# Output stage of a one-core mixture-of-experts block: the shift of a tile one tile later in VectorE's order, with five buffers for residual rows and four for normed rows

## The chip, the core and the metric

The kernel runs on one core of one Trainium2 chip. The metric is the device time in microseconds of one execution. Five engines take part, each with its own instruction queue: TensorE (PE, with PEld for its weight loads), VectorE (DVE), ScalarE (ACT), GpSimd (POOL) and SyncE (SP), which here issues most of the DMAs. Engines wait for each other by semaphores, and the order of the work on each engine is the order in which the code is written.

## The reference

All arithmetic is float32. 64 samples of 36 image patches, a class token and 32 text tokens are embedded to 69 rows of 256 numbers each, 4416 rows in all. Then:

```
h = tokens_and_text(x, txt)                      # 64 x 69 x 256
h = h + attention(layernorm(h))                  # 16 heads, low-rank q and kv; out @ W_o.T
n = layernorm(h)                                 # eps 1e-5, no gain or bias
h = h + moe(n)                                   # 8 experts, top 2 by n @ gate_w.T, softmax over the two
# moe: expert e: (silu(n @ w1[e].T) * (n @ w2[e].T)) @ w3[e].T, weighted by its probability
```

The change lies in the second line's last product, the addition to h, and the layernorm of the third line.

## The kernel before

The rows are held as 35 tiles of 128 (the last three hold 125, 125 and 70 real rows). The program is a sequence of blocks, and between two blocks every engine waits for all the others: `front` (embedding, first layernorm, down projection), `attention`, `output`, and `route_and_experts`. In the last one VectorE picks the top two experts of each row and numbers the slots, TensorE turns that into a list of rows for each expert tile, and then 76 expert tiles of 128 rows run, bound by TensorE, with rows gathered from `normed_rows` in HBM and results added to `out` in HBM.

`output` is the stage of the change. It goes through the N = 35 tiles in a software pipeline. For tile t:

- PE multiplies the attention result by W_o (and by a folded gate) into one of four PSUM banks: `ps_wo` (L927). It may run up to four tiles ahead of DVE's addition.
- DVE adds the residual rows into `h_out` (L939, shown as `store<-ps_wo,rows`, "the add"), takes statistics of them (L954, `stats`), combines these to mean and variance (L945, `mv`, "the aggregate"), and adds eps to the variance (L959, `spread`).
- POOL raises that to the power of -0.5 (L905, `rstd`).
- DVE multiplies minus the mean by rstd (L950, `shift`).
- ACT scales the gate scores (L915) and makes the normed rows `xn2` (L917) from `h_out`, rstd and shift.
- SP stores `h_out` to `out` (L868) and `xn2` to `normed_rows` (L871, and L874 for the last ones), 128 KB each, 128 rows of 1 KB. SP issues them in one fixed order: the store of `h_out` of tile t, then that of `xn2` of tile t - 2, then on to t + 1.

`h_out` and `xn2` are slices of one tensor `store`, so both read as `store` in the trace. There are four `h_out` and three `xn2` buffers. A semaphore for each buffer (`h_stored`, `xn2_stored`) is raised when its store has landed, and the add (L939) waits for the first, the scores (L915) for the second.

The order of DVE is written by hand as steps: step s does the add of tile s, the aggregate of tile s - 1, the shift of tile s - 2, the statistics of tile s, and the spread of tile s - 1.

Of the kernel before, what the change touches and what calls it, by code (L numbers as in the profile page):

```python
# [25 lines left out]
P = 128  # L26
# [10 lines left out]
D = 256  # L37
# [26 lines left out]
EPS = 1e-5  # L64
UNROLL = 8
MASKED = -1e30


def build(nc, patches, txt, w_lin, pos_tiled, offset_tiled, w_down, gamma, beta, w_uq, w_uk, w_uv, w_o, w_o_rows, w12, w3, out):
    fp32 = mybir.dt.float32  # L70
    i32 = mybir.dt.int32
    ALU = mybir.AluOpType
    ACT = mybir.ActivationFunctionType
    AX = mybir.AxisListType

    normed_rows = nc.dram_tensor("normed_rows", [PADDED, D], fp32, kind="Internal").ap()
    prob_rows = nc.dram_tensor("prob_rows", [PADDED, E], fp32, kind="Internal").ap()

    ctx = ExitStack()
    with ctx:  # L80
        def sem(name):
            return ctx.enter_context(nc.semaphore(name))

        def sb(stack, name, shape, dt=fp32):
            return stack.enter_context(nc.sbuf_tensor(name, shape, dt))

        def ps(stack, name, shape, dt=fp32):
# [14 lines left out]
        tie_rank = sb(ctx, "tie_rank", [P, E])  # L102
        tile_no = sb(ctx, "tile_no", [P, TILES])
        place = sb(ctx, "place", [P, P])
        token_f = sb(ctx, "token_f", [P, TOKEN_TILES])
        trash_row = sb(ctx, "trash_row", [P, 1])
        made = sem("route_consts")
        store = sb(ctx, "store", [P, 4 * ROW + 3 * D])
        h_out = [store[:, n * ROW:(n + 1) * ROW] for n in range(4)]
        xn2 = [store[:, 4 * ROW + n * D:4 * ROW + (n + 1) * D] for n in range(3)]  # L110
        h_stored = [sem(f"h_stored{n}") for n in range(4)]
        xn2_stored = [sem(f"xn2_stored{n}") for n in range(3)]

        until_gate(nc, sb, ps, sem, locals())
        route_and_experts(nc, ctx, sb, ps, sem, locals())
# [720 lines left out]
def output(nc, sb, ps, sem, env):  # L836
# [6 lines left out]
    with ExitStack() as ctx:  # L843
        iota_i = sb(ctx, "iota_i", [P, 2 * P + E + TILES + TOKEN_TILES], env["i32"])
        h_out, xn2, h_stored, xn2_stored = (env[n] for n in ("h_out", "xn2", "h_stored", "xn2_stored"))
        stats2 = [sb(ctx, f"stats2{n}", [P, 6]) for n in range(2)]
        mv2 = [sb(ctx, f"mv2{n}", [P, 2]) for n in range(3)]
        spread2 = [sb(ctx, f"spread2{n}", [P, 1]) for n in range(2)]
        rstd2 = [sb(ctx, f"rstd2{n}", [P, 1]) for n in range(3)]
        shift2 = [sb(ctx, f"shift2{n}", [P, 1]) for n in range(2)]  # L850
        ps_wo = [ps(ctx, f"ps_wo{n}", [P, 512])[:, 0:ROW] for n in range(4)]
        wo_done, h_out_ready = sem("wo_done"), sem("h_out_ready")
# [4 lines left out]
        block = ctx.enter_context(nc.Block())  # L857

        def steps(body):
            for s in range(N + 3):  # L860
                body(s, lambda k: 0 <= s - k < N)

        @block.sync
        def _(sp):
            for t in range(N):

                sp.wait_ge(h_out_ready, t + 1)
                sp.dma_start(out[t * P:(t + 1) * P, :], h_out[t % 4][:, 0:D]).then_inc(h_stored[t % 4], 16)  # L868
                if t >= 2:
                    sp.wait_ge(xn2_ready, t - 1)  # L870
                    sp.dma_start(normed_rows[(t - 2) * P:(t - 1) * P, :], xn2[(t - 2) % 3][:, :]).then_inc(xn2_stored[(t - 2) % 3], 16)  # L871
            for t in range(N - 2, N):
                sp.wait_ge(xn2_ready, t + 1)
                sp.dma_start(normed_rows[t * P:(t + 1) * P, :], xn2[t % 3][:, :]).then_inc(xn2_stored[t % 3], 16)  # L874

        @block.gpsimd
        def _(pool):
            made, ones = env["made"], env["ones"]

            parts = [("tie_rank", E, [[-1, E]], E, 0), ("tile_no", TILES, [[1, TILES]], 0, 0),  # L880
                     ("place", P, [[1, P]], 0, 0), ("token_f", N, [[P, N]], 1, 1),
                     ("trash_row", 1, [[0, 1]], PADDED + 1, 1)]
            at = 0
            for name, width, pattern, base, step in parts:
                pool.iota(iota_i[:, at:at + width], pattern=pattern, base=base, channel_multiplier=step).then_inc(made, 1)
                at += width
# [14 lines left out]
            for t in range(N):  # L901
                pool.wait_ge(spread2_done, t + 1)

                after(pool, xn2_ready, t - 2)
                pool.tensor_tensor(rstd2[t % 3][:, :], spread2[t % 2][:, :], minus_half[:, 0:1], ALU.pow).then_inc(rstd2_done, 1)  # L905

        @block.scalar
        def _(act):
            def body(s, active):
                if active(3):  # L910
                    t = s - 3
                    act.wait_ge(shift2_done, t + 1)

                    after(act, xn2_stored[t % 3], 16 * (t // 3))
                    act.activation(scores_all[:, t, :], h_out[t % 4][:, D:ROW], ACT.Copy,  # L915
                                   scale=rstd2[t % 3][:, 0:1]).then_inc(gate_copied, 1)
                    act.activation(xn2[t % 3][:, :], h_out[t % 4][:, 0:D], ACT.Identity, bias=shift2[t % 2][:, 0:1],  # L917
                                   scale=rstd2[t % 3][:, 0:1]).then_inc(xn2_ready, 1)
            steps(body)

        @block.tensor
# [9 lines left out]
        def _(dve):  # L931
            def body(s, active):
                if active(0):
                    dve.wait_ge(wo_done, s + 1)

                    after(dve, h_stored[s % 4], 16 * (s // 4))
                    after(dve, xn2_ready, s - 3)
                    n = real_rows(s)
                    dve.tensor_tensor(h_out[s % 4][0:n, :], ps_wo[s % 4][0:n, :], rows[0:n, s, :],  # L939
                                      ALU.add).then_inc(h_out_ready, 1)  # L940
                if active(1):
                    t = s - 1
                    dve.wait_ge(stats2_done, t + 1)
                    after(dve, shift2_done, t - 2)
                    dve.bn_aggr(mv2[t % 3][:, :], stats2[t % 2][:, :]).then_inc(mv2_done, 1)  # L945
                if active(2):
                    t = s - 2
                    dve.wait_ge(rstd2_done, t + 1)
                    after(dve, xn2_ready, t - 1)
                    dve.scalar_tensor_tensor(shift2[t % 2][:, :], mv2[t % 3][:, 0:1], -1.0, rstd2[t % 3][:, :], ALU.mult,  # L950
                                             ALU.mult).then_inc(shift2_done, 1)
                if active(0):
                    dve.wait_ge(h_out_ready, s + 1)
                    dve.bn_stats(stats2[s % 2][:, :], h_out[s % 4][:, 0:D]).then_inc(stats2_done, 1)  # L954
                if active(1):
                    t = s - 1
                    dve.wait_ge(mv2_done, t + 1)
                    after(dve, rstd2_done, t - 1)
                    dve.tensor_scalar(spread2[t % 2][:, :], mv2[t % 3][:, 1:2], EPS, None, ALU.add).then_inc(spread2_done, 1)  # L959
            steps(body)  # L960


def route_and_experts(nc, outer, sb, ps, sem, env):
# [9 lines left out]
    with ctx:  # L973
# [103 lines left out]
        def _(pool):  # L1077
# [9 lines left out]
            for n in range(3):  # L1087
                pool.wait_ge(env["xn2_stored"][n], 16 * len(range(n, NT, 3)))
# [3 lines left out]
            for n in range(4):  # L1092
                pool.wait_ge(env["h_stored"][n], 16 * len(range(n, NT, 4)))
            pool.wait_ge(probs_stored, 16)

            def body(s, par, active):
# [350 lines left out]
```

## Time and profile before

| | us |
|---|---|
| median of 3 runs (lowest to highest) | 871.18 (870.76 to 873.78) |
| the profiled execution | 870.1 |
| its span, first to last instruction | 868.3 |
| of that, `output` from PE's first product to SP's last issue | 349.3 to 394.9 |
| mean granted TensorE clock over the span | 0.987 of full speed |

Over the span PE is busy for 94%, DVE 50%, ACT 59%, POOL 47%. The chain of work that ended last goes for 51% of the span through PE. Times in the rows further down are in microseconds from the start of the span; the execution's own time is 1.8 us longer than its span.

### The profile page before, as it was taken

How to read it: one execution, taken by the hardware profiler on the slowest of the kernel's cores; microseconds unless marked ns; L12 is line 12 of the kernel's file. 1: busy time of each engine (PE TensorE's matmuls, PEld its weight loads, DVE VectorE, ACT ScalarE, POOL GpSimd, SP SyncE). 2: the span in 40 equal slices, each digit the busy share in tenths (PEclk: the TensorE clock that was granted, in tenths of full speed). 3: DMA queues.
4: the chain of work that ended last, by engine and by line, in shares of the span. 5: the costliest groups of instructions: out<-in, count | busy, mean ns of one | idle time of the engine just before them, and what ended most of it. 6: DMA issues, size and time to landing. Idle time of an engine off the chain costs nothing.

```text
span 868.3 us, 26794 instructions
## 1 busy us (share of the span) xinstructions
PE 817.6 (94%) x9851; PEld 714.4 (82%) x9852; DVE 433.0 (50%) x1332; ACT 508.1 (59%) x1302; POOL 404.8 (47%) x465
## 2 busy tenths in 40 slices
PE   6999989999999998987989999999999999999994
PEld 5999767777777775746989999999999999999994
DVE  3565588788888885787912222222222222222221
ACT  2565468888888887461955555555555555555550
POOL 2343322222222222440056666666666666666653
PEclk9999999999999999998999999999999999999997
DMA  9430103121100000468013333233223323333332
GB/s 313 131 115 13 49 3 113 34 65 35 41 11 17 16 3 3 161 223 336 29 44 51 51 50 49 49 49 49 49 43 49 48 46 48 48 49 49 49 45 25
DMA packets 44088, 57.53 MB, mean 66 GB/s; under 512 B 7744, under 2 KB 37056, under 8 KB 44000
## 3 DMA queue, kind: packets, MB, share of 16 engines
q0 software_dynamic: 17024, 20.25, 14.9%
q1 hardware_dynamic: 24224, 33.70, 11.8%
q10 hardware_dynamic: 2752, 2.37, 0.9%
q8 instruction: 60, 0.98, 0.5%
q14 instruction: 28, 0.23, 0.1%
HBM read 34.60 MB, written 19.41 MB: 62 GB/s over the span
## 4 chain that ended last, share of the span: by engine, by line
PE 51%; DVE 2%; DMA 1%; issue 0%; POOL 0%; POOLq 0%; DVEq 0%
PE ps_h L1366 31%; PE ps_y L1375 15%; PE ps_xt_moe L1356 2%; PE ps_h L1340 1%; PE ps_y L170 1%; DMA out<-y_sb,dest 0%; DMA x_in<-normed_rows,source_i 0%; DVE at_row L1211 0%; POOL out L1126 0%; DVE running L1178 0%; DVE work L1192 0%; DVE slot_f L1193 0%; DVE dense L1219 0%; DVE in_tile L1208 0%; DVE tile_expert L1216 0%
## 5 line engine op out<-in xcount | busy, mean ns | idle before, releaser
L1366 PE MATMUL ps_h<-x_t,w_tile 128*128 128x128 f32 x2432 | 284.0, 275 | 0.0
L1366 PEld LDWEIGHTS ps_h<-x_t,w_tile 128*128 128x128 f32 x2432 | 277.6, 192 | 0.1
L1258 DVE TENSOR_TENSOR hidden_t<-gated,ps_h 128x512 f32<-128x512 f32 x76 | 52.1, 686 | 247.0 <-PE ps_h L1366 247.0
L1302 ACT ACTIVATE w_tile<-W 128x1024 f32 x152 | 152.4, 1049 | 25.6 <-issue 25.5
L1375 PE MATMUL ps_y<-W,hidden_t 128*128 x608 | 143.7, 379 | 0.0
L1126 POOL DMA_INDIRECT out<-y_sb,dest x76 | 123.3, 1622 | 31.1 <-issue 24.2
L1296 ACT ACTIVATE x_t<-ps_xt_moe 128x256 f32<-128x256 f32 x76 | 29.1, 383 | 173.3 <-PE ps_xt_moe L1356 173.3
L1112 POOL DMA_INDIRECT prob_in<-prob_rows,prob_at x76 | 76.9, 1012 | 92.6 <-DVE weight L1267 83.4
L1375 PEld LDWEIGHTS ps_y<-W,hidden_t 128*128 128x128 f32 x608 | 109.8, 190 | 11.8
L610 POOL TENSOR_TENSOR store<-store,inv_sum 128x144 f32<-128x144 f32 (+2 forms) x66 | 44.2, 698 | 120.0 <-DVE inv_sum L823 120.0
L641 ACT ACTIVATE W<-ring 24x384 f32<-24x384 f32 (+2 forms) x192 | 86.1, 481 | 8.9 <-PE ring L736 8.4
L1082 POOL DMA_INDIRECT x_in<-normed_rows,source x74 | 78.6, 1062 | 24.7 <-issue 22.1
L736 PE MATMUL ring<-ident,store 128*24 128x128 f32 (+2 forms) x396 | 62.4, 285 | 9.1 <-ACT W L641 8.2
L627 ACT ACTIVATE g_sb<-ps_gv 128x144 f32<-128x144 f32 x256 | 53.6, 296 | 25.7 <-PE ps_gv L707 25.7
L736 PEld LDWEIGHTS ring<-ident,store 128*24 128x24 f32 (+2 forms) x396 | 34.1, 113 | 28.1 <-ACT W L641 15.3
L501 PE MATMUL ps_emb<-W,W 128*128 128x256 f32 x228 | 54.2, 389 | 0.4 <-DMA W<-patches 0.4
L1271 DVE TENSOR_SCALAR y_sb<-ps_y,weight 128x256 f32<-128x256 f32 x76 | 36.8, 484 | 34.8 <-PE ps_y L1375 26.0
L806 DVE SCALAR_TENSOR_TENSOR masked<-ps_s,blocked 128x846 f32<-128x846 f32 x32 | 33.3, 1039 | 37.2 <-PE ps_s L720 37.2
L705 PE MATMUL ps_gv<-c_t,absorbed 64*128 64x141 f32 x256 | 47.6, 306 | 4.1 <-ACT g_sb L627 3.8
L338 POOL TENSOR_TENSOR rstd<-spread_z,minus_half 128x2 f32<-128x2 f32 x35 | 24.2, 690 | 53.6 <-DVE spread_z L415 53.6
L501 PEld LDWEIGHTS ps_emb<-W,W 128*128 128x128 f32 x228 | 43.2, 197 | 6.0 <-issue 0.7
L705 PEld LDWEIGHTS ps_gv<-c_t,absorbed 64*128 64x128 f32 x256 | 34.2, 186 | 16.9 <-issue 13.5
(176 smaller groups left out, 1379.8 us busy)
## 6 DMA issues: line engine op xcount, KB each, us to landing
W<-w SPq DMA_DIRECT2D x24, 512.0 KB, 5.7
W<-patches SPq DMA_DIRECT2D x19, 384.0 KB, 6.4
out<-store SPq DMA_DIRECT2D x35, 128.0 KB, 1.8
normed_rows<-store SPq DMA_DIRECT2D x35, 128.0 KB, 1.7
c_swap<-c_t SPq DMA_DIRECT2D x32, 69.8 KB, 2.1
rows<-txt ACTq DMA_DIRECT2D x3, 512.0 KB, 19.4
prob_in<-prob_rows,prob_at POOLq DMA_INDIRECT x76, 2.4
out<-y_sb,dest POOLq DMA_INDIRECT x76, 3.8
```

What stands on the lines that cost most here:

```text
L501: mm = pe.matmul(ps_emb[m % 2], patch_sb[m % LOADS][:, k, :], w_lin_sb[:, k, :], start=(k == 0), stop=(k == FK - 1))
L627: last = act.activation(g_sb[s % 2][:, a, :, h:h + 2, :].rearrange("p j h q -> p h j q"), ps_g[k][:, :, a * S:a * S + SLOTS * ROWS].rearra ...
L641: act.activation(p_t[m % 2][0:KEYS[k], at:at + 3 * P], turned_bank(s, r)[0:KEYS[k], 0:3 * P], ACT.Copy).then_inc(pt_copied, 1)
L705: pe.matmul(ps_g[0][:, h, :], absorbed[0:PROJ, 2 * half + h, :], c_t[0:PROJ, b * S:b * S + REACH], start=True, stop=True)
L736: mm = pe.transpose(turned_bank(s, r)[0:KEYS[k], j * P:(j + 1) * P], probs[m % 3][:, o, at:at + KEYS[k]], ident[:, :])
L1082: pool.indirect_dma_start(out=x_in[par][:, :], out_offset=None, in_=normed_rows[:, :], in_offset=bass.IndirectOffsetOnAxis(ap=index, axis= ...
L1112: pool.indirect_dma_start(out=prob_in[par][:, :], out_offset=None, in_=prob_rows[:, :], in_offset=bass.IndirectOffsetOnAxis(ap=prob_at[par ...
L1126: pool.indirect_dma_start(out=out[:, :], out_offset=bass.IndirectOffsetOnAxis(ap=dest[par][:, 0:1], axis=0), in_=y_sb[par][:, :], in_offse ...
L1258: dve.tensor_tensor(hidden_t[1 - par][:, :, :].rearrange("p c t -> p (c t)"), gated[:, :], ps_h[1 - par][:, 1, :], ALU.mult).then_inc(hidd ...
L1302: last = act.activation(w_tile[par][:, k, :], W12[k][:, bass.ds(expert * (2 * HID), 2 * HID)], ACT.Copy)
L1366: mm = pe.matmul(ps_h[1 - par][:, half, c * P:(c + 1) * P], w_tile[1 - par][:, k, half * HID + c * P:half * HID + (c + 1) * P], x_t[1 - pa ...
L1375: mm = pe.matmul(ps_y[par][:, 0:D], hidden_t[par][:, c, :], W3[:, bass.ds(down_expert * (HK * D) + c * D, D)], start=(c == 0), stop=(c == ...
```

## The change

DVE's shift of a tile moves from step t + 2 to step t + 3. What lives longer for that reason gets one more buffer: `h_out` has five (`H_BUFS`), `xn2` four (`X_BUFS`), `mv2` and `rstd2` four each. SP's store of `xn2` comes one tile later in its order: after the store of `h_out` of tile t now follows that of `xn2` of tile t - 3. The number of instructions and of stores is the same, and so is every operation. `store` grows by 2080 bytes in each partition. At the head of the last block POOL waits for four and five store semaphores in place of three and four.

```diff
+H_BUFS, X_BUFS = 5, 4
...
-        store = sb(ctx, "store", [P, 4 * ROW + 3 * D])
+        store = sb(ctx, "store", [P, H_BUFS * ROW + X_BUFS * D])
...
-            for s in range(N + 3):
+            for s in range(N + 4):
...
-                sp.dma_start(out[t * P:(t + 1) * P, :], h_out[t % 4][:, 0:D]).then_inc(h_stored[t % 4], 16)
-                if t >= 2:
-                    sp.wait_ge(xn2_ready, t - 1)
-                    sp.dma_start(normed_rows[(t - 2) * P:(t - 1) * P, :], xn2[(t - 2) % 3][:, :]).then_inc(xn2_stored[(t - 2) % 3], 16)
-            for t in range(N - 2, N):
+                sp.dma_start(out[t * P:(t + 1) * P, :], h_out[t % H_BUFS][:, 0:D]).then_inc(h_stored[t % H_BUFS], 16)
+                if t >= 3:
+                    sp.wait_ge(xn2_ready, t - 2)
+                    sp.dma_start(normed_rows[(t - 3) * P:(t - 2) * P, :],
+                                 xn2[(t - 3) % X_BUFS][:, :]).then_inc(xn2_stored[(t - 3) % X_BUFS], 16)
+            for t in range(N - 3, N):
...
-                after(pool, xn2_ready, t - 2)
-                pool.tensor_tensor(rstd2[t % 3][:, :], spread2[t % 2][:, :], minus_half[:, 0:1], ALU.pow).then_inc(rstd2_done, 1)
+                after(pool, xn2_ready, t - 3)
+                pool.tensor_tensor(rstd2[t % 4][:, :], spread2[t % 2][:, :], minus_half[:, 0:1], ALU.pow).then_inc(rstd2_done, 1)
...
-                    after(dve, h_stored[s % 4], 16 * (s // 4))
-                    after(dve, xn2_ready, s - 3)
+                    after(dve, h_stored[s % H_BUFS], 16 * (s // H_BUFS))
+                    after(dve, xn2_ready, s - H_BUFS + 1)
...
-                    after(dve, shift2_done, t - 2)
-                    dve.bn_aggr(mv2[t % 3][:, :], stats2[t % 2][:, :]).then_inc(mv2_done, 1)
-                if active(2):
-                    t = s - 2
+                    after(dve, shift2_done, t - 3)
+                    dve.bn_aggr(mv2[t % 4][:, :], stats2[t % 2][:, :]).then_inc(mv2_done, 1)
+                if active(3):
+                    t = s - 3
                     dve.wait_ge(rstd2_done, t + 1)
                     after(dve, xn2_ready, t - 1)
```

On VectorE, in the middle of the stage, this is one step and the beginning of the next before the change. The number behind mv2, stats2, rstd2, shift2, spread2 and ps_wo is that of the buffer: mv22 is buffer 2 of mv2.

```order
L939 TENSOR_TENSOR store<-ps_wo1,rows 128x264 [waits xn2_ready,h_stored1,wo_done]
L945 BN_AGGR mv22<-stats20 128x2 [waits shift2_done,stats2_done]
L950 SCALAR_TENSOR_TENSOR shift21<-mv21,rstd21 128x1 [waits xn2_ready,rstd2_done]
L954 BN_STATS stats21<-store 128x6 [waits h_out_ready]
L959 TENSOR_SCALAR spread20<-mv22 128x1 [waits rstd2_done,mv2_done]
L939 TENSOR_TENSOR store<-ps_wo2,rows 128x264 [waits xn2_ready,h_stored2,wo_done]
L945 BN_AGGR mv20<-stats21 128x2 [waits shift2_done,stats2_done]
L950 SCALAR_TENSOR_TENSOR shift20<-mv22,rstd22 128x1 [waits xn2_ready,rstd2_done]
```

In these rows spread20 is made from mv22 near the end of one step, and the shift of the very next step needs the rstd22 that POOL makes of it. After the change the same two steps read so:

```order
L941 TENSOR_TENSOR store<-ps_wo1,rows 128x264 [waits xn2_ready,h_stored4,wo_done]
L947 BN_AGGR mv20<-stats20 128x2 [waits shift2_done,stats2_done]
L952 SCALAR_TENSOR_TENSOR shift20<-mv22,rstd22 128x1 [waits xn2_ready,rstd2_done]
L956 BN_STATS stats21<-store 128x6 [waits h_out_ready]
L961 TENSOR_SCALAR spread20<-mv20 128x1 [waits rstd2_done,mv2_done]
L941 TENSOR_TENSOR store<-ps_wo2,rows 128x264 [waits xn2_ready,h_stored0,wo_done]
L947 BN_AGGR mv21<-stats21 128x2 [waits shift2_done,stats2_done]
L952 SCALAR_TENSOR_TENSOR shift21<-mv23,rstd23 128x1 [waits xn2_ready,rstd2_done]
```

The kinds and their order inside a step are the same. What moved is whose shift stands there: spread20 is made of mv20, and the next step's shift uses mv23 and rstd23, the tile before it, while mv20's own shift comes a step later.

## Rows read from the trace of the kernel before

**Rows 1.** Waits between 350.4 and 394.6: us in total, times, longest.

```profile
DVE shift L950 <- POOL rstd L905: 8.6, 35, 0.7
```

**Rows 2.** Timeline of one steady step: start, duration, engine, line.

```profile
358.22 0.14 DVE L959 TENSOR_SCALAR spread<-mv 128x1 f32<-128x1 f32 x1
358.27 0.42 DVE L939 TENSOR_TENSOR store<-ps_wo,rows 128x264 f32<-128x264 f32 x1
358.43 0.54 POOL L905 TENSOR_TENSOR rstd<-spread,minus_half 128x1 f32<-128x1 f32 x1 [0.66 <-DVE spread L959]
358.61 0.17 DVE L945 BATCH_NORM_AGGREGATE mv<-stats 128x2 f32<-128x6 f32 x1
358.82 0.33 SPq L871 DMA_DIRECT2D normed_rows<-store  x1
359.01 0.16 DVE L950 SCALAR_TENSOR_TENSOR shift<-mv,rstd 128x1 f32<-128x1 f32 x1 [0.23 <-POOL rstd L905]
359.09 0.42 DVE L954 BATCH_NORM_STATS2 stats<-store 128x6 f32<-128x256 f32 x1
359.19 0.43 SPq L868 DMA_DIRECT2D out<-store  x1
...
359.41 0.59 ACT L917 ACTIVATE store<-store,shift,rstd 128x256 f32<-128x256 f32 x1
359.42 0.14 DVE L959 TENSOR_SCALAR spread<-mv 128x1 f32<-128x1 f32 x1
```

**Rows 3.** Timeline at the head of the stage.

```profile
349.26 10.53 PEld L927 LDWEIGHTS ps_wo<-w_o_sb,o_t 128*128 128x128 f32 x48 [1.03 <-issue]
...
350.46 0.43 DVE L939 TENSOR_TENSOR store<-ps_wo,rows 128x264 f32<-128x264 f32 x1 [12.29 <-PE ps_wo L927]
```

**Rows 4.** Timeline of SP's DMA issues (SPq) alone.

```profile
367.60 0.79 SPq L868 DMA_DIRECT2D out<-store  x1
...
368.91 0.67 SPq L868 DMA_DIRECT2D out<-store  x1
...
370.46 0.43 SPq L868 DMA_DIRECT2D out<-store  x1
370.93 0.45 SPq L871 DMA_DIRECT2D normed_rows<-store  x1
371.43 0.46 SPq L868 DMA_DIRECT2D out<-store  x1
...
393.69 1.20 SPq L874 DMA_DIRECT2D normed_rows<-store  x2
...
395.28 6.32 SPq L1070 DMA_DIRECT2D W<-w  x13
```

**Rows 5.** First block: a GpSimd power beside VectorE, and line 434 as a whole.

```profile
42.24 0.69 POOL L338 TENSOR_TENSOR rstd<-spread_z,minus_half 128x2 f32<-128x2 f32 x1 [1.93 <-DVE spread_z L415]
...
42.60 0.17 DVE L429 BATCH_NORM_AGGREGATE mv_h<-stats_h 128x2 f32<-128x6 f32 x1
42.69 0.26 DVE L434 TENSOR_TENSOR cn<-z_sb,rstd 128x128 f32<-128x128 f32 x1
...
L434 DVE TENSOR_TENSOR cn<-z_sb,rstd x35: 254/257/292, 21.7 to 95.3; 128x128 f32<-128x128 f32 x35
```

**Rows 6.** Groups by line and shape in attention: busy us, mean ns.

```profile
L831 DVE TENSOR_TENSOR store<-store,row_max 128x288 f32<-128x288 f32 x22 | 24.4, 1107 | 0.0
...
L831 DVE TENSOR_TENSOR store<-store,row_max 128x414 f32<-128x414 f32 x22 | 12.7, 577 | 0.0
```

**Rows 7.** Windows: us, PE, PEld, DVE, ACT, POOL busy, granted clock, DMA share, GB/s.

```profile
357.00:366.00 9.00, 8.79 (x36) 5.83 (x34) 7.42 (x39) 6.13 (x16) 4.13 (x8) 1.00 0.64 217
...
392.00:395.00 3.00, 0.00 (x0) 0.00 (x0) 0.57 (x5) 2.04 (x5) 1.08 (x2) 0.50 0.52 175
```

**Rows 8.** Landing times of the normed stores between 360 and 372.

```profile
DMA to landing us min/median/max: 1.7/1.7/3.2
```

**Rows 9.** Timeline where the next block begins.

```profile
395.33 4.86 PE L170 MATMUL ps_y<-W,ident 128*128 128x256 f32 x14 [7.82 <-PEq L843]
```

More of the change, by code:

```diff
@@ L107, in build @@
         made = sem("route_consts")
-        store = sb(ctx, "store", [P, 4 * ROW + 3 * D])
[L109 to L112, printed above, removed]
+        store = sb(ctx, "store", [P, H_BUFS * ROW + X_BUFS * D])
+        h_out = [store[:, n * ROW:(n + 1) * ROW] for n in range(H_BUFS)]
+        xn2 = [store[:, H_BUFS * ROW + n * D:H_BUFS * ROW + (n + 1) * D] for n in range(X_BUFS)]
+        h_stored = [sem(f"h_stored{n}") for n in range(H_BUFS)]
+        xn2_stored = [sem(f"xn2_stored{n}") for n in range(X_BUFS)]
         until_gate(nc, sb, ps, sem, locals())
@@ L846, in output @@
         stats2 = [sb(ctx, f"stats2{n}", [P, 6]) for n in range(2)]
-        mv2 = [sb(ctx, f"mv2{n}", [P, 2]) for n in range(3)]
+        mv2 = [sb(ctx, f"mv2{n}", [P, 2]) for n in range(4)]
         spread2 = [sb(ctx, f"spread2{n}", [P, 1]) for n in range(2)]
-        rstd2 = [sb(ctx, f"rstd2{n}", [P, 1]) for n in range(3)]
+        rstd2 = [sb(ctx, f"rstd2{n}", [P, 1]) for n in range(4)]
         shift2 = [sb(ctx, f"shift2{n}", [P, 1]) for n in range(2)]
@@ L867, in _ @@
                 sp.wait_ge(h_out_ready, t + 1)
[L868 to L872 removed]
+                sp.dma_start(out[t * P:(t + 1) * P, :], h_out[t % H_BUFS][:, 0:D]).then_inc(h_stored[t % H_BUFS], 16)
[4 more added lines that the diff above has]
+            for t in range(N - 3, N):
                 sp.wait_ge(xn2_ready, t + 1)
[L874 removed]
+                sp.dma_start(normed_rows[t * P:(t + 1) * P, :], xn2[t % X_BUFS][:, :]).then_inc(xn2_stored[t % X_BUFS], 16)
         @block.gpsimd
@@ L912, in body @@
                     act.wait_ge(shift2_done, t + 1)
[L914 to L918, printed above, removed]
+                    after(act, xn2_stored[t % X_BUFS], 16 * (t // X_BUFS))
+                    act.activation(scores_all[:, t, :], h_out[t % H_BUFS][:, D:ROW], ACT.Copy,
+                                   scale=rstd2[t % 4][:, 0:1]).then_inc(gate_copied, 1)
+                    act.activation(xn2[t % X_BUFS][:, :], h_out[t % H_BUFS][:, 0:D], ACT.Identity, bias=shift2[t % 2][:, 0:1],
+                                   scale=rstd2[t % 4][:, 0:1]).then_inc(xn2_ready, 1)
             steps(body)
@@ L934, in body @@
                     dve.wait_ge(wo_done, s + 1)
-                    after(dve, h_stored[s % 4], 16 * (s // 4))
-                    after(dve, xn2_ready, s - 3)
+                    after(dve, h_stored[s % H_BUFS], 16 * (s // H_BUFS))
+                    after(dve, xn2_ready, s - H_BUFS + 1)
                     n = real_rows(s)
-                    dve.tensor_tensor(h_out[s % 4][0:n, :], ps_wo[s % 4][0:n, :], rows[0:n, s, :],
+                    dve.tensor_tensor(h_out[s % H_BUFS][0:n, :], ps_wo[s % 4][0:n, :], rows[0:n, s, :],
                                       ALU.add).then_inc(h_out_ready, 1)
@@ L943, in body @@
                     dve.wait_ge(stats2_done, t + 1)
-                    after(dve, shift2_done, t - 2)
-                    dve.bn_aggr(mv2[t % 3][:, :], stats2[t % 2][:, :]).then_inc(mv2_done, 1)
-                if active(2):
-                    t = s - 2
+                    after(dve, shift2_done, t - 3)
+                    dve.bn_aggr(mv2[t % 4][:, :], stats2[t % 2][:, :]).then_inc(mv2_done, 1)
+                if active(3):
+                    t = s - 3
                     dve.wait_ge(rstd2_done, t + 1)
                     after(dve, xn2_ready, t - 1)
-                    dve.scalar_tensor_tensor(shift2[t % 2][:, :], mv2[t % 3][:, 0:1], -1.0, rstd2[t % 3][:, :], ALU.mult,
+                    dve.scalar_tensor_tensor(shift2[t % 2][:, :], mv2[t % 4][:, 0:1], -1.0, rstd2[t % 4][:, :], ALU.mult,
                                              ALU.mult).then_inc(shift2_done, 1)
@@ L953, in body @@
                     dve.wait_ge(h_out_ready, s + 1)
-                    dve.bn_stats(stats2[s % 2][:, :], h_out[s % 4][:, 0:D]).then_inc(stats2_done, 1)
+                    dve.bn_stats(stats2[s % 2][:, :], h_out[s % H_BUFS][:, 0:D]).then_inc(stats2_done, 1)
                 if active(1):
@@ L958, in body @@
                     after(dve, rstd2_done, t - 1)
-                    dve.tensor_scalar(spread2[t % 2][:, :], mv2[t % 3][:, 1:2], EPS, None, ALU.add).then_inc(spread2_done, 1)
+                    dve.tensor_scalar(spread2[t % 2][:, :], mv2[t % 4][:, 1:2], EPS, None, ALU.add).then_inc(spread2_done, 1)
             steps(body)
@@ L1085, in gather @@
                     bounds_check=last_token).then_inc(x_loaded[par], 16)
-            for n in range(3):
-                pool.wait_ge(env["xn2_stored"][n], 16 * len(range(n, NT, 3)))
+            for n in range(X_BUFS):
+                pool.wait_ge(env["xn2_stored"][n], 16 * len(range(n, NT, X_BUFS)))
             pool.wait_ge(source_ready, 1)
@@ L1091, in _ @@
                 gather(n, source_i[:, n:n + 1])
-            for n in range(4):
-                pool.wait_ge(env["h_stored"][n], 16 * len(range(n, NT, 4)))
+            for n in range(H_BUFS):
+                pool.wait_ge(env["h_stored"][n], 16 * len(range(n, NT, H_BUFS)))
             pool.wait_ge(probs_stored, 16)
```

## The prediction

> **What bounds the stage now.** I looked first for the waits inside the output stage. One fits the change: the shift waits for GpSimd's rstd in all 35 steps, 8.6 us in total [rows 1]. That total does not yet say what a step costs, because the wait could be filled by something else, so I read one steady step in the timeline [rows 2]. VectorE starts the spread at 358.22 and the next one at 359.42: a step is 1.20 us (over the stage it is 1.205). Within it the chain is closed. The spread starts at 358.22, POOL starts 0.21 later and takes 0.54, the shift starts 0.04 after POOL's end at 359.01, the statistics 0.08 later, the next spread 0.33 later: 0.21 + 0.54 + 0.04 + 0.08 + 0.33 = 1.20. The reader is to see that nothing else enters this sum: the power of tile t starts after the spread of its step, and the statistics and the spread of the next tile are queued behind the shift that waits for it. That loop, and neither the work of VectorE nor PE, sets the pace.
>
> PE is not the bound: its 48 weight loads, four to a tile, took 10.53 us at the head of the stage [rows 3], 0.88 a tile. ACT makes the normed rows from 359.41 in 0.59 and idles before the next ones [rows 2].
>
> **The change, part by part.**
>
> *The shift one step later.* After it, rstd of a tile has a whole step more to arrive. It was late by 0.23 a step [rows 2], so a step of slack covers it, and the loop above is open. What is left is VectorE's own pace. From start to start: spread to add 0.05, add to aggregate 0.34, shift to statistics 0.08, statistics to spread 0.33 [rows 2]. The trace of the stage doesn't show aggregate to shift without the wait; the nearest row is the first block, where an operation behind an aggregate started 0.09 after it (42.60 to 42.69) [rows 5]. The sum is 0.89 to 0.90. Bounds for that one unseen gap: 0.05, the smallest gap in the step, and 0.17, the aggregate's whole duration, so 0.85 (where PE's 0.88 would rule) to 0.97 a step. I take 0.90, which is above PE's 0.88; PE stays just ahead.
>
> *The buffers.* The additional waits (add for h_stored and the ACT of five tiles before, scores for the store of four before) have room at 0.90 a step. A normed buffer is held from ACT's start: 0.80 of ACT work, 0.03 to SP's issue, 1.7 to landing [rows 8], 2.5 us, plus one h_out issue of 0.49 that may stand before it: 3.0, against 4 x 0.90 = 3.6. They cost nothing by themselves while stores land in 1.7; queued behind a late ACT would be SP's next store of h_out, and behind that VectorE's add. The larger tensor and the two more waits of POOL at the head of the next block (it is idle there for tens of microseconds) cost nothing.
>
> *SP, which is late next.* Each tile needs two issues. Before, they begin 0.37 apart and SP then pauses: 0.33 and 0.43 of work in 1.20 [rows 2]. That looks like 0.76, but the durations grow when issues follow each other without a pause: 370.46, 370.93, 371.43, that is 0.47 and 0.50 from start to start [rows 4]. The longest unbroken train is the 13 weight loads behind the stage, 6.32 us [rows 4]; less the last one's 0.43 that is 5.9 for 12 steps, 0.49 each. So two stores cost 0.98 a tile, above VectorE's 0.90. The lower bound is the paused pair's 0.37 + 0.47 = 0.84, at which VectorE would remain the bound; I take 0.985 because it comes from trains, and at 0.90 a tile there is no room for a pause.
>
> The Trainium skill, page "DMA: Bandwidth & Descriptors", section "Issuing engines are not separate DMA queues", says that a sequencer's time to start a DMA is usually small relative to the DMA itself. By that, SP would not limit here and the sum would be the one of the first rival. The Trainium skill and this trace differ for these stores: an issue in a train takes 0.49, two of them more than a step.
>
> *Sum.* The first adds go at about 0.89 each from 350.46 [rows 3], so the fourth starts near 353.1; its step contains the first shift (0.43 later), ACT's end is 0.99 after the shift's start [rows 2], and the first normed store is issued at 354.6. From there SP has 31 + 35 = 66 issues without a pause: 66 x 0.4925 = 32.5, end at 387.1. Before, SP's last issue ends at 393.69 + 1.20 = 394.89 [rows 4]. That is 7.8 less. In this trace two issues took 0.79 and 0.67 in place of 0.43 [rows 4], 0.6 together, where stores landed late (up to 3.2, [rows 8]). Before, a pause took that in; in a train it is paid. 7.8 - 0.6 = 7.2.
>
> *What follows the stage.* The next block begins 0.39 after SP's last issue (394.89 to 395.28, [rows 4]), so SP's end carries through. TensorE was idle for 7.8 us before it and restarted at the lower level (0.50, that is 1.2 GHz) [rows 7, 9]. After the change PE is led by the adds, still four tiles ahead, and idles for some 7 us; I expect the same cold restart and no gain there. All else moves earlier as a whole.
>
> The profiled execution took 870.1 (span 868.3 and 1.8 around it): 870.1 - 7.2 = 862.9. The median of the runs is 871.18: 864.0. I predict the middle, 863.5.
>
> **Rivals.**
>
> *VectorE keeps the pace.* SP gets by with 0.90 a tile or less. For it: a pair with pauses needs only 0.84 [rows 2]. Against: the trains. The stage would then have 35 tiles at 0.30 less, 10.5, of which some 0.6 is lost at the head, where steps were already short: 9.9, 860.6 by the middle of the two bases. Chance 0.14.
>
> *The shift waits for POOL all the same.* Now the shift comes 0.43 into the step (counted from the add), and POOL's power runs from 0.16 to 0.70 of it: they overlap, which they never did before. Both read two SBUF tensors. In attention there is such a hindrance: VectorE's subtraction takes 1107 ns for 288 columns but 577 for 414 [rows 6], and the shorter one is the one beside GpSimd. If the shift had to wait for POOL's end, the statistics would start at 0.70 + 0.04 + 0.08, and the step be 1.20 again: no gain, 870.6. Against it stands the first block: the same kind of power, 0.69 long, and inside it VectorE's product of two SBUF tensors, starting 0.45 in (ours would start 0.27 into one of 0.54), took 0.26 [rows 5]; of its 35 the longest took 292 ns against a median of 257, and it started 0.09 after the aggregate. A lock for POOL's full span would have shown as 0.24 or more. The Trainium skill, page "SBUF — State Buffer", section "Who interferes with whom", has the rule: a VectorE instruction with two SBUF inputs contends with a GpSimd instruction that reads SBUF, and the second to issue fully blocks. By that rule the sum is this rival's. Rows 6 agree with it, rows 5 do not, and rows 5 hold the operation of this case. Chance 0.09.
>
> *Stores hold it.* Two stores a tile in 0.985 in place of 1.205 raise the DMA engines' share from 0.64 [rows 7] to 0.78. If the late landings of up to 3.2 [rows 8] became common, a normed buffer would be held for 0.83 + 0.49 + 3.2 + 0.05 = 4.6 us and four of them give 1.14 a tile: 2.2 us gained, 868; with half as much lateness, 866. Chance 0.08.
>
> *Slower.* The same ring, from the point where landing takes over 3.45 us for each store (4 x 1.205 less 0.83, 0.49 and 0.05): beyond it a step is longer than before. At 4.1 it is 1.37, and 35 x 0.16 = 5.7 us are lost, 877. Against it: 3.2 is the longest seen. Chance 0.03.
>
> **How the numbers follow.** The likeliest case, SP's train, has 0.66. Its own range: VectorE's gap is covered by SP, late issues cost 0 to 2 us, the runs themselves scatter by 1 to 2: 861.8 to 866. With the fast rival below and half of the stores' case above, the range for 8 in 10 is 860.5 to 867.3. A measurement tells about 0.5%, 4.4 us. Faster: 0.66 + 0.14 + 0.05 = 0.85. Same: 0.09 + 0.03 = 0.12. Slower: 0.03.
>
> **What the profile after would show.** The shift's wait for rstd gone or below 1 us in total. In the first ten tiles steps of 0.90, later near 0.98, with ACT waiting for a normed store or the add for h_out. SP's issues 0.43 to 0.46 long, back to back, up to the end near 387. PE waiting less, and the clock at 0.50 again when the next block begins. I am wrong in the step on SP if steps stay at 0.90 to the end with pauses in SP; wrong on the loop if they stay at 1.2; wrong on the stores if landing grows past 2.5 us in the median.

## The result, and the profile after

| | before | after |
|---|---|---|
| median of 10 runs each, us | 870.84 | 864.38 |
| lowest to highest | 869.49 to 873.78 | 861.75 to 877.26 |
| profiled execution (its span) | 870.1 (868.3) | 866.28 (864.5) |
| granted clock over the span | 0.987 | 0.987 |

The ratio is 0.9927, with a 95% interval from 0.9907 to 0.9947: about 6.4 us faster. The 877.26 is one disturbed run; the ratio here and those of the experiments leave such runs out, the medians do not.

The loop through GpSimd is gone. This is the sixth step of the timeline after the change; the rows of before are [rows 2]:

```profile
354.08 0.43 DVE L941 TENSOR_TENSOR store<-ps_wo,rows 128x264 f32<-128x264 f32 x1
354.23 0.54 POOL L907 TENSOR_TENSOR rstd<-spread,minus_half 128x1 f32<-128x1 f32 x1 [0.35 <-DVE spread L961]
354.43 0.17 DVE L947 BATCH_NORM_AGGREGATE mv<-stats 128x2 f32<-128x6 f32 x1
354.52 0.13 DVE L952 SCALAR_TENSOR_TENSOR shift<-mv,rstd 128x1 f32<-128x1 f32 x1
354.56 0.42 DVE L956 BATCH_NORM_STATS2 stats<-store 128x6 f32<-128x256 f32 x1
354.90 0.14 DVE L961 TENSOR_SCALAR spread<-mv 128x1 f32<-128x1 f32 x1
354.97 0.43 DVE L941 TENSOR_TENSOR store<-ps_wo,rows 128x264 f32<-128x264 f32 x1
```

Three things are to be seen. The step is 354.97 - 354.08 = 0.89, where it was 1.20. The shift starts 0.09 after the aggregate's start and waits for nothing. It stands in the middle of POOL's power (354.23 to 354.77) and takes 0.13, less than the 0.16 of [rows 2].

The waits of the stage, from 349.7 to 388.7 (us in total, times, longest), no longer hold the row of [rows 1]:

```profile
ACT scores_all L917 <- DVE shift L952: 5.5, 2, 4.7
ACT scores_all L917 <- DMA normed_rows<-store: 5.4, 16, 1.6
DVE shift L952 <- ACT store L919: 1.2, 2, 0.8
DVE store L941 <- ACT store L919: 1.1, 3, 0.6
DVE store L941 <- DMA out<-store: 0.7, 1, 0.7
```

The first row is the fill of the pipeline at its head. The second is the new wait: ACT waits 16 times for a normed buffer to come free, and behind it VectorE waits a little for ACT and for a buffer of `h_out`. The longest of VectorE's waits, 0.82 ahead of the add at 365.64, the profile puts down to PE. At PE's steady rate (below) its products of that tile were done by about 364.7. The store that frees this add's buffer was issued at 361.95 and landed 3.6 later, at 365.5, so it is the more likely releaser. What is late there is told by SP's own queue, the answer to [rows 4]:

```profile
350.10 3.00 SPq L869 DMA_DIRECT2D out<-store  x4
353.72 0.33 SPq L872 DMA_DIRECT2D normed_rows<-store  x1
354.09 0.43 SPq L869 DMA_DIRECT2D out<-store  x1
...
362.94 1.80 SPq L869 DMA_DIRECT2D out<-store  x1
...
373.64 0.76 SPq L872 DMA_DIRECT2D normed_rows<-store  x1
...
379.35 1.04 SPq L869 DMA_DIRECT2D out<-store  x1
...
386.81 1.58 SPq L876 DMA_DIRECT2D normed_rows<-store  x3
388.78 6.44 SPq L1072 DMA_DIRECT2D W<-w  x13
```

From 353.72 to 388.39 SP never pauses: 34.67 us for 66 issues. Three of them are long, by 1.80 - 0.45, 0.76 - 0.45 and 1.04 - 0.45, 2.25 together. The rest is 32.42, 0.491 an issue. VectorE's first sixteen steps take 0.89 each. The eighteen after them take 1.09 on the mean: five are long, behind SP's three long issues (1.76 and 1.25, 1.50, 1.66 and 1.26), and the six between 368.6 and 374.5 take 0.98 each, SP's rate:

```profile
369.59 0.43 DVE L941 TENSOR_TENSOR store<-ps_wo,rows 128x264 f32<-128x264 f32 x1
370.59 0.43 DVE L941 TENSOR_TENSOR store<-ps_wo,rows 128x264 f32<-128x264 f32 x1
370.64 0.30 ACT L917 ACTIVATE scores_all<-store,rstd 128x8 f32<-128x8 f32 x1 [0.18 <-DMA normed_rows<-store]
```

Here a step is 1.00, and ACT has waited 0.18 for a store. The windows (columns as in [rows 7]) show the DMA engines at 0.78 where they had 0.64 (0.65 in this same window); this is not full:

```profile
357.00:366.00 9.00, 9.00 (x42) 7.72 (x41) 8.18 (x47) 6.63 (x18) 5.29 (x10) 1.00 0.70 231
366.00:379.00 13.00, 12.78 (x58) 10.53 (x57) 11.91 (x66) 10.42 (x27) 6.69 (x13) 1.00 0.78 260
```

The first of these two rows shows who sets the 0.89 of the first sixteen steps. PE is busy for all of 9.00 us, and its row is

```profile
359.67 10.62 PE L929 MATMUL ps_wo<-w_o_sb,o_t 128*128 128x264 f32 x47
```

Less the last product's 0.39 that is 10.23 for 46 starts, 0.222 each, and 0.89 for the four of a tile. VectorE by itself can be faster: when PE has got ahead, as behind the long step, two adds follow each other in 0.87 (367.76 and 368.63), and in the later profiles many do so in 0.86. So TensorE is the pace at the head of the stage, and SP's queue the pace further on.

Behind the stage the next block's first products run at the low level again, and for longer than before. The chain of work that ended last:

```profile
388.84 8.96 PE ps_y L171 x28
```

And the same view of before:

```profile
395.33 7.88 PE ps_y L170 x28
```

These are a fill, made at the start of the next block to bring the clock back (14 products, each two in the trace). They start at 0.50 of full speed, as they did before, and now stay there for longer: by windows of 1 us until about 394.3, 5.4 us, where it was 3.3 us before. Why is not known.

For the comparisons below, each profile is cut at the same marks: the first add (L941), the first weight issue of the next block (L1072), the first product of the prefix sums behind the fill (L1332), and the first and last `hidden_t` of the experts (VectorE's product of `gated` and `ps_h`). All in us, as the timeline gives them:

| profile | first add at | first add to weights (the stage) | weights to prefix | weights to experts | experts |
|---|---|---|---|---|---|
| before | 350.5 | 44.8 | 7.8 | 46.3 | 412.1 |
| after | 349.6 | 39.2 | 8.9 | 49.0 | 412.2 |
| e1_buffers_only | 349.0 | 44.8 | 8.0 | 46.5 | 412.1 |
| e2_shift_only | 350.1 | 54.6 | 8.5 | 50.2 | 412.1 |
| e3_pairs | 352.5 | 35.7 | 7.8 | 46.6 | 412.2 |
| e4_warm | 349.2 | 38.6 | 6.2 | 46.7 | 412.1 |
| e5_more_buffers | 348.2 | 38.9 | 9.0 | 49.3 | 412.2 |
| e6_bridge | 352.4 | 39.6 | 7.8 | 46.6 | 412.1 |
| e7_warm_bridge | 351.7 | 38.9 | 6.2 | 45.1 | 413.1 |
| e8_all | 348.5 | 35.6 | 6.2 | 44.9 | 412.2 |
| e9_act_issues | 351.9 | 35.2 | 9.1 | 49.3 | 412.2 |
| e10_all_nine | 351.5 | 36.0 | 6.2 | 45.1 | 412.1 |

Before against after: the stage gives 5.7, the blocks ahead of it 0.8 by their own scatter (first adds between 348.2 and 352.5 over all kernels, though no instruction ahead is changed), and the way from the weights to the experts takes 2.7 back. 5.7 + 0.8 - 2.7 = 3.8, which is the difference of the two profiled executions (870.1 - 866.28). Single times of one kernel lie 2 or 3 us and more apart (861.75 to 867.6 after), and the blocks ahead are one source of it, so the stage column is the sharper measure of a change to the stage, and the ratio over the runs the measure of the whole.

The stage column has one scatter of its own. In the profiles of e3, e6 and e10 TensorE's clock is at 0.50 for some three microseconds at the head of the stage, with the same products there as in the others, where it is at 1.00. The same microsecond in e10 and in e8:

```profile
351.00:352.00 1.00, 1.00 (x3) 0.79 (x3) 0.49 (x2) 0.00 (x0) 1.00 (x7) 0.50 0.00 0
351.00:352.00 1.00, 1.00 (x6) 0.87 (x5) 1.00 (x7) 0.23 (x2) 0.56 (x1) 1.00 0.47 161
```

The first two steps of these three then take 0.9, 1.1 and 1.0 more than the 0.89 each of the others, and this is in their stage column.

### The profile page after: what moved, and what is told of

It is laid out like the page before. It is cut to its first block, busy times and chain, and to the rows that moved or that the text cites. A ratio compares the mean times of both kernels' runs of the same rounds, so it can differ in the third digit from the quotient of the medians.

```text
span 864.5 us, 26790 instructions
## 1 busy us (share of the span) xinstructions
PE 813.7 (94%) x9851; PEld 717.9 (83%) x9852; DVE 431.2 (50%) x1332; ACT 508.1 (59%) x1302; POOL 404.7 (47%) x465
## 4 chain that ended last, share of the span: by engine, by line
PE 51%; DVE 2%; DMA 1%; issue 1%; POOL 0%; POOLq 0%; DVEq 0%
PE ps_h L1368 32%; PE ps_y L1377 15%; PE ps_xt_moe L1358 2%; PE ps_h L1342 1%; PE ps_y L171 1%; DMA out<-y_sb,dest 0%; DMA x_in<-normed_rows,source_i 0%; DVE at_row L1213 0%; POOL out L1128 0%; DVE running L1180 0%; DVE work L1194 0%; DVE slot_f L1195 0%; DVE dense L1221 0%; DVE in_tile L1210 0%; DVE tile_expert L1218 0%
## 5 line engine op out<-in xcount | busy, mean ns | idle before, releaser
L737 PEld LDWEIGHTS ring<-ident,store 128*24 128x24 f32 (+2 forms) x396 | 34.1, 114 | 28.0 <-ACT W L642 15.4
L807 DVE SCALAR_TENSOR_TENSOR masked<-ps_s,blocked 128x846 f32<-128x846 f32 x32 | 33.3, 1039 | 37.2 <-PE ps_s L721 37.2
```

The costliest lines, as they stand in the source:

```text
L737: mm = pe.transpose(turned_bank(s, r)[0:KEYS[k], j * P:(j + 1) * P], probs[m % 3][:, o, at:at + KEYS[k]], ident[:, :])
```

## The experiments

### The buffers alone

VectorE's and SP's order of before, with the buffers of after for `h_out` and `xn2`.

```diff
+H_BUFS, X_BUFS = 5, 4      # on the kernel before, its order unchanged
```

> The order of before with five h_out and four normed buffers. My theory, that the step was the loop spread, power, shift, statistics: steps stay at 1.205 and the time at 870.8, within 1.5. The rival, that the buffers brought the gain: steps below 1.2 and a time near 864.4.

Measured: 872.89, ratio 1.0017 (0.9993 to 1.004), stage 44.8. The median is 0.6 above the range that was expected; the kernel before, timed beside it, had 871.85, and the ratio tells no difference. The wait is as it was in [rows 1] (same columns, 350.4 to 394.6):

```profile
DVE shift L951 <- POOL rstd L906: 8.6, 35, 0.7
```

More buffers in front of a loop that doesn't run through them change nothing.

### The order alone

```diff
-H_BUFS, X_BUFS = 5, 4
+H_BUFS, X_BUFS = 4, 3
```

> The shift one tile later, but with four h_out and three normed buffers as before. Theory: the add of a tile then needs ACT's end of the tile four before, whose shift stands in the step just ahead, so a step is 0.43 + 0.99 + 0.05 = 1.47; 35 x 0.265 = 9.3 us slower than before, 880. The rival, that the buffers are only a precaution: 864.4 as with the whole change.

Measured: 882.46, ratio 1.0114 (1.0074 to 1.0153), slower than before. The 34 steps take 49.9 us, 1.47 on the mean. That this is the 1.47 that was expected is chance: the first three take 0.89, the other 31 take 1.52 each. The waits between 350.4 and 394.6, and two steps of the timeline:

```profile
DVE store L941 <- ACT store L919: 15.1, 27, 0.6
```

```profile
371.07 0.43 DVE L941 TENSOR_TENSOR store<-ps_wo,rows 128x264 f32<-128x264 f32 x1 [0.57 <-ACT store L919]
371.51 0.12 DVE L952 SCALAR_TENSOR_TENSOR shift<-mv,rstd 128x1 f32<-128x1 f32 x1
...
372.59 0.43 DVE L941 TENSOR_TENSOR store<-ps_wo,rows 128x264 f32<-128x264 f32 x1 [0.45 <-ACT store L919]
```

The loop has not gone, it has moved. With four buffers the add of tile s needs the buffer of tile s - 4, so it waits for ACT's normed rows of that tile. Their shift now stands in step s - 1, directly behind the add there: add at 371.07, shift at 371.51, ACT's two operations, next add at 372.59 (this step is 1.52). The shift later with the old buffers costs 10 us; with the new ones it is a gain. The run took back both kinds of buffer at once. Its waits hold the one for ACT's end, which frees `h_out`, and none for a store of normed rows, so by the trace it is the fifth `h_out` buffer that counts. The prediction's "they cost nothing by themselves" is right, and it doesn't say this other half: the order needs them.

### More buffers still

```diff
-H_BUFS, X_BUFS = 5, 4
+H_BUFS, X_BUFS = 6, 5
```

> The whole change with one more buffer of each kind (six h_out, five normed). Theory, SP's issues are the bound: steps are 0.89 for a few tiles more, but SP's train is as long as before, 66 x 0.49, and so is the time: 864.4 within 1.5. The rival, that landing times and buffers hold the stage after the change (ACT waited 5.4 us in total for stores): 860 to 862.

Measured: 864.5, ratio 0.991 (0.9881 to 0.994), not to be told from after. The adds end earlier (32.2 us for them, 33.9 after the change), the stage hardly (38.9 against 39.2), because SP's train is where it was. Its end:

```profile
385.22 1.43 SPq L876 DMA_DIRECT2D normed_rows<-store  x3
387.03 6.22 SPq L1072 DMA_DIRECT2D W<-w  x13
```

The first add of this profile is 1.5 earlier than that of after, and SP's last store is issued 1.7 earlier (386.65 against 388.39). VectorE's waits in the later half of the stage are thus SP's rate handed on through buffers, and no buffer takes them away from the end.

### Fewer issues: normed rows stored two tiles at a time

```diff
-H_BUFS, X_BUFS = 5, 4
+H_BUFS, X_BUFS = 5, 6      # three pairs
...
+            def store_pair(j):
+                sp.wait_ge(xn2_ready, 2 * j + 2)
+                sp.dma_start(normed_rows[2 * j * P:2 * (j + 1) * P, :].rearrange("(a p) d -> p a d", p=P),
+                             env["xn2_pair"][j % (X_BUFS // 2)]).then_inc(xn2_stored[j % (X_BUFS // 2)], 16)
...
+                if t >= 4 and t % 2 == 0:
+                    store_pair((t - 4) // 2)
```

> The whole change, and SP stores normed rows two tiles at a time (six buffers as three pairs): 1.5 issues a tile in place of 2, the same bytes in the same rows of 1 KB. Theory, that SP's issues at 0.49 each are the bound after the change: SP needs 0.74 a tile, VectorE's 0.89 becomes the step, the stage ends some 4 us earlier, 860.3. The rival, that the DMA engines are the bound (share 0.78): no change, 864.4.

Measured: 861.44, ratio 0.9867 (0.9826 to 0.9908), stage 35.7, 3.4 less than after, although it has the cold head of 0.9. By the ratio it is 0.0060 below after, with intervals that just touch. SP issues 1.5 times a tile and has pauses again, as between 361.52 and 361.90 here:

```profile
360.12 0.38 SPq L870 DMA_DIRECT2D normed_rows<-store  x1
360.55 0.97 SPq L876 DMA_DIRECT2D out<-store  x2
361.90 0.38 SPq L870 DMA_DIRECT2D normed_rows<-store  x1
```

```profile
370.00:380.00 10.00, 10.00 (x47) 8.54 (x46) 9.92 (x58) 9.18 (x24) 5.74 (x12) 1.00 0.96 319
```

PE is busy for the whole window and VectorE for 9.92 of 10 us; nearly all steps are 0.86 to 0.89. The stores go at 319 GB/s, where after the change they went at 258 in the same window, and the DMA engines reach 0.96. So at 0.78 it was not they that held the stage, it was the number of issues. Nor was it the two further normed buffers: e5 has more of both kinds than after and gains 0.3 in the stage. The same row says that now the DMA engines are close to full as well, with PE and VectorE.

### The same issues, on a second queue

ACT issues the normed store of every third tile, behind its normed rows of the next one; SP leaves these out. Sizes and number of stores are those of after.

```diff
-                if t >= 3:
+                if t >= 3 and t % 3:
...
+                    if t % 3 == 1:
+                        act.wait_ge(xn2_ready, t)
+                        act.dma_start(normed_rows[(t - 1) * P:t * P, :],
+                                      xn2[(t - 1) % X_BUFS][:, :]).then_inc(xn2_stored[(t - 1) % X_BUFS], 16)
```

> The whole change, but ACT issues the normed store of every third tile, behind its work on the next tile; SP is left with 5 issues for 3 tiles, 0.82 a tile. Theory, that 0.49 is the cost of an issue on SP's own queue: ACT needs (3 x 0.75 + 0.45) / 3 = 0.90 a tile and sets the step, and the stage, 39.2 in the profile after the change, takes some 36 to 36.5. The rival, that the cost is one common to both queues: the stage stays at 39.

Measured: 864.92, ratio 0.9889 (0.9842 to 0.9936), stage 35.2, the shortest of all and 4.0 below after. ACT's issues (number, shortest/median/longest in ns) and a window:

```profile
L925 ACTq DMA_DIRECT2D normed_rows<-store x12: 326/349/362, 356.1 to 385.7; - x12
```

```profile
370.00:380.00 10.00, 10.00 (x47) 8.53 (x46) 9.92 (x59) 8.90 (x23) 6.43 (x12) 1.00 0.90 298
```

This is the cleanest reading of the 0.49: the same 70 DMAs of 128 KB, spread over two queues, no longer hold VectorE, so the time belongs to one queue's unbroken train and not to the stores. Which part of the queue sets it, no run shows. The stage is shorter than the 36 to 36.5 expected: nearly all steps are 0.86 to 0.89, and not held to 0.90 by ACT. Against e3 the 35.2 is no gain, since e3's 35.7 has the cold head of 0.9. By the ratio the whole gains 3.3 us on after, with intervals that overlap. The profiled execution gains only 0.8, mainly because its first add comes 2.3 later.

### Keeping TensorE's clock up across the border

Two places behind the stage showed a low clock: the head of the next block (L171) and the head of the experts. In e4_warm 16 idle products are put behind TensorE's last tile of the output stage; in e6_bridge the 8 idle products ahead of the experts become 11; e7_warm_bridge has both. These products compute nothing that is used.

```diff
+        ps_idle = ps(ctx, "ps_idle", [P, 512])[:, 0:D]
...
+            fill(pe, ps_idle, env["ident"][:, :], env["W3"][:, 0:D], 16)       # e4, e7: behind PE's loop in output
...
-            fill(pe, idle_bank, ident[:, :], idle_columns, 8)
+            fill(pe, idle_bank, ident[:, :], idle_columns, 11)                 # e6, e7
```

> The whole change, and 16 idle products on PE behind its last tile of the output stage, into a bank of their own. Theory, that the head of the next block waits for PE's fill at the lower clock (8.96 us for 14 products in the profile after the change, 7.88 before): the fill takes 6.2 us, and 2 to 2.7 us are gained, 862. The rival, that VectorE's chain is what counts there: 864.4.

> The whole change, and 11 in place of 8 idle products on PE between the last row count and the first expert tile, where the profile after the change shows PE idle for 1.9 us and then 3.9 us at 0.50 of the clock. Theory, that this cold stretch comes and goes from run to run and costs some 2 us where it comes: no execution has it, 862.5, and a smaller scatter. The rival, that it costs nothing on the whole: 864.4.

> The whole change with both fills, that behind the output stage and that ahead of the experts. Theory: 2 to 2.7 us at the head of the routing block and some 2 at the head of the experts, 860. The rival, that the clock falls elsewhere instead: 864.

Measured: e4_warm 866.7, ratio 0.9928 (0.9901 to 0.9954); e6_bridge 866.59, 0.9934 (0.9908 to 0.9959); e7_warm_bridge 861.87, 0.9883 (0.9856 to 0.991). In its profile e4_warm does what it should:

```profile
387.86 6.28 PE L171 MATMUL ps_y<-W,ident 128*128 128x256 f32 x28 [0.90 <-PEq L844]
```

```profile
388.00:390.00 2.00, 2.00 (x10) 1.77 (x11) 1.86 (x5) 0.00 (x0) 0.00 (x0) 1.00 0.64 120
```

TensorE waits 0.90 there, not 8.44 as after the change or 7.82 as in [rows 9], the clock stays at 1.00, and the 28 products take 6.28, not 8.96. The table has 6.2 to the prefix sums, in place of 8.9. Yet neither fill alone shows in the timed runs; the two together are 0.0044 below after, with intervals that still touch. The times expected were missed: 862 (e4) and 862.5 (e6) clearly, 860 (e7) by 1.9. A possible reason, not shown: the second place takes back at times what the first gives. Behind the gathers that the experts wait for, after had the one and then the other of these windows:

```profile
431.00:432.00 1.00, 0.41 (x2) 0.20 (x2) 0.20 (x2) 0.38 (x1) 0.00 (x0) 0.91 0.48 131
433.00:434.00 1.00, 1.00 (x7) 1.00 (x6) 0.00 (x0) 0.66 (x2) 0.69 (x2) 0.50 0.04 8
```

TensorE is fully busy in the second at 0.50: the experts start cold. e2, e4, e5 and e9 did so in their profiles too; before, e1, e3 and e6 and the two-fill kernels didn't. How often that happens in the timed runs isn't shown by them, since only one run of each is profiled, and so the size of either fill's gain stays open. In e7's profile the experts themselves take 1 us longer than in all others (413.1), which is not explained.

### All together

e8_all has the pairs, 12 idle products behind the output stage and 11 ahead of the experts; e10_all_nine is the same with 9 in place of 12.

> Normed stores in pairs and both fills (12 products behind the output stage, since it ends sooner). Theory: the gains add, some 4 us from SP and some 4 from the clock, 856.5. The rival, that with pairs PE's gap behind the stage is short enough anyway and the fill gives nothing: 859 to 860.

> As the version with pairs and both fills, but 9 products behind the output stage in place of 12: in that version's profile PE's fill ended 1.3 us after SP's last issue and held the next block back. Theory: the stage takes 34.4 in place of 35.7, the head of the routing block stays warm, and the median is the best of all, 857 to 860 by where the clock of the blocks ahead falls. The rival: with 9 the clock falls before the next block and the 1.3 us are lost again there.

Measured: e8_all 862.03, ratio 0.9884 (0.9859 to 0.9909); e10_all_nine 861.51, ratio 0.9863 (0.9827 to 0.9899), which is 859.4 on the 871.37 of before and within what was expected. e8_all missed its 856.5 by 5.5: its ratio is not below that of the pairs alone (0.9867), so on top of the pairs the timed runs show no gain from the fills. In e8_all the fill had become the end of the stage, 1.3 us after SP's last store was issued (382.59 against 383.90):

```profile
378.56 5.34 PE L173 MATMUL ps_idle<-W,ident 128*128 128x256 f32 x24
382.26 0.33 SPq L882 DMA_DIRECT2D normed_rows<-store  x1
384.15 2.32 SPq L1080 DMA_DIRECT2D W<-w  x5
```

With nine products the fill ends ahead of SP, and the clock holds all the same (6.2 to the prefix):

```profile
382.53 4.05 PE L173 MATMUL ps_idle<-W,ident 128*128 128x256 f32 x18
386.81 0.33 SPq L882 DMA_DIRECT2D normed_rows<-store  x1
387.53 3.06 SPq L1080 DMA_DIRECT2D W<-w  x6
```

But the stage did not become shorter by the 1.3: it is 36.0, not the 34.4 that was expected. In this profile SP's last store itself comes later, 35.7 after the first add (387.14 - 351.48), where in e8_all it was 34.1 (382.59 - 348.51). These rows of SP hold a part of it:

```profile
366.77 1.59 SPq L877 DMA_DIRECT2D out<-store  x2
368.90 1.28 SPq L877 DMA_DIRECT2D out<-store  x2
```

Two tiles take 2.13 and 2.33 there, up to the next pair at 371.23; from 371.23 to 379.85 they take 1.72, and the two issues of a row are usually 0.97 long. In e8_all two tiles took 1.66 from 363.96 to 378.91. The larger part stands at the head: e10 is one of the profiles with the cold head, and its first two steps take 2.77, where e8's take 1.78. So 1.0 of the 1.6 between the two is TensorE's clock. What set the slower stores in the one and not in the other wasn't separated. By the ratio the best of all kernels are e10_all_nine (0.9863) and e3_pairs (0.9867), which can't be told from each other or from e7, e8 and e9.

## Why the prediction was right, point by point

**The loop.** Spread, power, shift, statistics were what set 1.20, and nothing hidden stood behind them: with the shift a step later the wait is gone and the first steps are 0.89 (0.90 predicted). The unseen gap from aggregate to shift is 0.09, as the nearest row of the first block had it. That the pace came out right is in part luck: shift to statistics takes 0.04 and not 0.08, VectorE's own step is thus 0.86, below TensorE's 0.89, and TensorE sets it. The prediction had TensorE just ahead of VectorE; it is the other way round, and since SP is slower than both, this changed nothing in the sum.

**The buffers.** Right as stated (e1), with the complement that the new order with the old buffers is 10 us slower (e2). One long step behind a store that landed after 3.6 did run them out, and with one more of each the adds end sooner (e5), but the stage doesn't.

**GpSimd beside VectorE's shift.** The rival of the lock is refuted: the shift runs inside POOL's power and takes 0.13. The rows of the first block, which hold the same GpSimd operation, foretold this, and the rows of attention did not. The rule of the Trainium skill ("SBUF — State Buffer", section "Who interferes with whom") does not hold for this pair of one-column operations; for the 288 columns of [rows 6] no run here has tested it further.

**SP's train.** Right in mechanism and rate: 0.491 an issue against 0.4925. Three runs bear it out from three sides: fewer issues with the same bytes (e3, -3.4 in the stage), the same issues on two queues (e9, -4.0), and more buffers in front of the same train (e5, -0.3). The Trainium skill's rule that an issue is usually small beside its DMA ("DMA: Bandwidth & Descriptors", section "Issuing engines are not separate DMA queues") would have given the first rival. An issue is smaller than its DMA here too (0.49 against 1.8 to landing), but the DMAs overlap and the issues don't: it is the train of the 128 KB stores that decides, 0.98 a tile against the 0.89 of TensorE and the 0.86 of VectorE.

**The late issues.** This term was mis-sized: 0.6 in the prediction, 2.25 in the profile (in e5, whose train is of the same kind, issues of 1.85, 0.72 and 0.81: 2.03 beyond 0.45 each). With the train's start as predicted (4.1 us after the first add) the sum is 4.09 + 32.42 + 2.25 = 38.76 from the first add to SP's last issue. Predicted was 387.7 - 350.46 = 37.2. The whole miss in the stage, 1.5, is this term.

**What follows the stage.** "The same cold restart and no gain there" was right for the clock's level and wrong in taking it for neutral. In the profile after, the head of the next block took 1.1 longer and the head of the experts 1.6 more. The medians differ by 6.4 (by the interval of the ratio 4.6 to 8.1), the profiles by 3.8; that the profiled run of after has more of this than most would fit, but is not shown. The prediction's 7.2 is 0.8 above what the medians show, while the stage alone fell 1.5 short of it. That the time came closer than the stage did is luck, within the scatter of the runs: how the 0.8 divides between late issues, cold heads and the blocks ahead can't be told from timed runs. The time itself, 864.38 where 863.5 was predicted, lies in the likeliest case's own range. A slip without effect: the rival "Slower" gives 876.3 by its own sum (870.6 + 5.7), not 877.

## What to carry to other kernels

Before an operation in a software pipeline is moved a step later, count for each buffer whose turn it is in the new order: the same move was 10 us of loss with four and three buffers and 6 us of gain with five and four. When a wait is gone, look which engine is next by its own rate (here TensorE at 0.89, not VectorE at 0.86). Then look at the queue that issues the DMAs as at an engine of its own, and take the duration of an issue from an unbroken train, not from an issue after a pause. Where that queue bound here, fewer and larger DMAs or a second issuing engine shortened the stage, and more buffers did not. A single profile of each kernel is not enough to compare them by: look at the clock at every border first.

## What the runs showed of the hardware

**An issue's cost depends on what stands before it.** SP's issue of a 128 KB store takes 0.33 after a pause and 0.49 from start to start in a train; the 512 KB weight loads have 0.50 (6.44 for 13 in the rows after, less the last one's 0.45, in 12 steps), and e3's 256 KB stores 0.49 in a train (370.10 to 370.59). After a pause, those 256 KB stores, of 256 rows where the others have 128, take 0.38. From ACT's queue, with a pause between, it is 0.35.

**Three issues of SP stood still where stores were slow.** The long issue at 362.94 falls where the DMA engines' rate breaks down and then trickles. This is the DMA view of 363 to 365, in 40 slices:

```profile
GB/s 328 348 348 266 369 205 144 62 144 246 287 369 328 307 369 246 123 41 0 0 0 0 0 0 0 164 0 20 0 20 0 20 0 0 20 20 0 0 20 20
...
q14 instruction: 1, 0.01, 1.2%
...
out<-store SPq DMA_DIRECT2D x1, 128.0 KB, 3.3
```

From 363.9 on hardly anything moves, at 20 GB/s a slice, as if one of the 16 engines still had packets to deliver; the store takes 3.3 to land, where 1.8 is the median. In the same stretch, and in the 2 us before it, a queue of the kind "instruction" moves a packet:

```profile
q8 instruction: 1, 0.02, 4.5%
```

Before the change such packets lie at 367 to 370, where [rows 4] has its two long issues. That the loading of instructions delays one engine's share of a store, and SP behind it, is what these rows suggest; no run isolates it, and it stays open.

**A lower clock at a border varies from profile to profile.** With the same code at the place, the head of the experts started at 0.50 in some profiles (after, e5, e9) and at full speed in others (before, e1, e3), 1.6 us apart in the way from the prefix sums to the experts. The head of the output stage did the same: 0.50 in e3, e6 and e10, full speed in the other nine, about 1 us apart in the first two steps.
